# VectorE instead of POOL splits off the low parts of expert 0's weights, and later

**Profiler page.** The page is one execution under the profiler, slowest core; times in us unless marked ns, Lnnn a source line. Parts: engine busy times, 40 slices in busy tenths (PEclk is TensorE's granted clock), DMA queues, the critical chain, the costliest instruction groups (busy, mean ns, idle before and its releaser), DMA issues.

```text
span 214.7 us, 3359 instructions
## 1 busy us (share of the span) xinstructions
PE 159.9 (75%) x1137; PEld 152.5 (71%) x1137; DVE 147.6 (69%) x399; ACT 109.3 (51%) x239; POOL 100.4 (47%) x145
## 2 busy tenths in 40 slices
PE   7750000328985275999999999999999999999910
PEld 7420000317975275999999999999999999999910
DVE  2369679977969721586894994985968949946400
ACT  2184799800161102575785765747757857744100
POOL 3066659950440077100087285483681881804480
PEclk9985555556996567699999999999999999999995
DMA  3999000000222227801945946938849530401340
GB/s 78 314 360 317 3 3 0 0 0 5 98 98 101 101 56 222 305 0 34 338 71 128 347 61 178 296 42 260 235 45 357 128 70 6 51 0 15 37 50 0
DMA packets 18419, 25.82 MB, mean 120 GB/s; under 512 B 6816, under 2 KB 12448, under 8 KB 18400
## 3 DMA queue, kind: packets, MB, share of 16 engines
q1 hardware_dynamic: 14544, 20.53, 28.1%
q0 software_dynamic: 3856, 5.06, 14.2%
HBM read 21.35 MB, written 4.49 MB: 120 GB/s over the span
## 4 chain that ended last, share of the span: by engine, by line
PE 56%; DVE 16%; POOL 9%; issue 7%; DMA 5%; ACT 3%; SPq 1%; POOLq 1%; DVEq 0%; ACTq 0%
PE ps L526 15%; PE ps L489 11%; PE ps L490 11%; PE ps L491 11%; PE ps L480 3%; POOL out L1207 2%; DVE chosen L798 2%; DMA ctx_sb<-in_ctxT 2%; PE ps L536 2%; DMA out<-y,scatter_ids 2%; ACT att L623 2%; DMA xg<-xn_rows,gather_ids 1%; POOL guess L1144 1%; POOL move L1143 1%; DVE oh_lo L912 1%
## 5 line engine op out<-in xcount | busy, mean ns | idle before, releaser
L1207 POOL DMA_INDIRECT out<-y,scatter_ids x24 | 41.9, 1746 | 59.1 <-DVE y L1012 54.3
L489 PE MATMUL ps<-xt_hi,w_hi 128*128 128x288 f32 (+1 forms) x176 | 53.8, 306 | 1.6 <-DVE xt_lo L974 1.6
L491 PE MATMUL ps<-xt_lo,w_hi 128*128 128x288 f32 (+1 forms) x176 | 53.3, 303 | 0.0
L490 PE MATMUL ps<-xt_hi,w_lo 128*128 128x288 f32 (+1 forms) x176 | 53.2, 302 | 0.0
L286 DVE TENSOR_TENSOR w_lo<-raw,w_hi 128x688 fp32r<-128x688 f32 (+2 forms) x42 | 35.1, 849 | 0.2
L489 PEld LDWEIGHTS ps<-xt_hi,w_hi 128*128 128x128 f32 (+1 forms) x176 | 34.0, 193 | 1.7 <-DVE xt_lo L974 1.7
L1197 POOL DMA_INDIRECT xg<-xn_rows,gather_ids x24 | 25.2, 1052 | 20.9 <-DVE gather_ids L960 13.9
L490 PEld LDWEIGHTS ps<-xt_hi,w_lo 128*128 128x128 f32 (+1 forms) x176 | 34.0, 193 | 0.0
L491 PEld LDWEIGHTS ps<-xt_lo,w_hi 128*128 128x128 f32 (+1 forms) x176 | 33.9, 192 | 0.0
L683 ACT CAST w_hi<-raw 128x688 fp32r<-128x688 f32 (+1 forms) x42 | 32.5, 790 | 0.2
L526 PE MATMUL ps<-h_hi,w_hi 128*128 128x288 f32 (+1 forms) x84 | 25.1, 304 | 0.0
(11 more groups left out here) (154 smaller groups left out, 303.2 us busy)
## 6 DMA issues: line engine op xcount, KB each, us to landing
raw<-in_down SPq DMA_DIRECT2D x8, 640.0 KB
raw<-in_gate SPq DMA_DIRECT2D x8, 624.0 KB
raw<-in_up SPq DMA_DIRECT2D x8, 624.0 KB
xn_rows<-xn SPq DMA_DIRECT2D x2, 528.0 KB, 3.0
xs<-in_x SPq DMA_DIRECT2D x1, 1024.0 KB, 6.1
raw<-in_down_rest SPq DMA_DIRECT2D x16, 48.0 KB
raw<-in_gate SPq DMA_DIRECT2D x8, 64.0 KB
raw<-in_up SPq DMA_DIRECT2D x8, 64.0 KB
```

Of the source, the lines that this page charges most:

```text
L489: nc.tensor.matmul(out, hi_w, xt_hi[:, k, :], start=(first and k == 0), stop=False)
L490: nc.tensor.matmul(out, lo_w, xt_hi[:, k, :], start=False, stop=False)
L491: last = nc.tensor.matmul(out, hi_w, xt_lo[:, k, :], start=False, stop=(end and k == KC - 1))
L1207: pool.indirect_dma_start(out=out_rows, in_=y[e % 2][t][:], in_offset=None, out_offset=bass.IndirectOffsetOnAxis(ap=scatter_ids[0:rows, c: ...
```

**Starting point.**

- time, median of 3 runs: 216.6 us (215.48 to 217.07)
- the profiled execution: its own time, its span: 216.46 us, 214.7 us
- PE, DVE, ACT, POOL busy: 159.9, 147.6, 109.3, 100.4 us
- chain that ended last: PE 56%, DVE 16%, POOL 9%, issue 7%, DMA 5%
- `choose` and the mask after it: first instruction, start of the mask: 37.65 us, 48.04 us
- the lists are written; the first gather starts: 75.41 to 75.64 us; 75.78 us
- PE transposes expert 0's tokens; first product: 81.08 us; 83.52 us
- granted TensorE clock 83 to 86, 86 to 89, 89 to 92, 92 to 95 us: 0.50, 0.50, 0.91, 1.00
- mean time between two experts' token transposes, from expert 1 on: 14.8 us

**Computes.**

```python
x = x + attention_map(ctx_512, layernorm(x))   # sim -> top 76 of 256 per row -> sigmoid, symmetrised
x = x + moe(layernorm(x))
# moe: 8 experts, 2 chosen for each of 1024 tokens, H = 256, F = 688
g = einsum('th,efh->etf', xf, gate_w)
u = einsum('th,efh->etf', xf, up_w)
y = einsum('etf,ehf->eth', silu(g) * u, down_w)
out = einsum('te,eth->th', combine, y)
```

**Change tried.** The loop that makes the low parts of expert 0's weights leaves POOL's program. DVE's program gets the same six subtractions (and the one for the rest of the down weights) with the helper that it uses for the other experts: four before `x_lo(0)`, two after it, all behind the lists.

```diff
@@ VectorE, behind the lists
+            for i in range(len(GU_PIECES)):
+                w_low(0, i)
             x_lo(0)
+            for i in range(len(GU_PIECES), NP):
+                w_low(0, i)
             for e in range(E):
                 hidden(e, 0)
@@ POOL, behind ln_bias
-            for i in range(NP):
-                pool.wait_ge(w_hi_ready, i + 1)
-                if i < NP - 1:
-                    split_low(nc.gpsimd, 0, i).then_inc(w_lo_ready, 1)
-                else:
-                    step(split_low(nc.gpsimd, 0, i))
-                    step(split_low_rest(nc.gpsimd, 0))
-                    pool.sem_inc(w_lo_ready, 1)
```

**After the run.** New time over old: 0.9624, so faster.

| | before | after |
|---|---|---|
| time, median (lowest to highest) | 216.25 us (215.48 to 217.07), 4 runs | 211.0 us (207.74 to 213.78), 4 runs |
| ratio after to before | | 0.9624, interval 0.9558 to 0.969 |
| timed again in more rounds | 216.02 us (214.71 to 218.39), 11 runs | 210.46 us (208.07 to 210.89), 6 runs |
| ratio of that timing | | 0.9749, interval 0.9709 to 0.979 |
| the profiled execution: time, span | 216.46 us, 214.7 us | 209.91 us, 208.2 us |

The kernel became faster. The first ratio leaves out the two slowest of the four executions after the change as disturbed, so it gives 8.1 us where the medians of all give 5.25 us. The second timing gives 5.6 us by the medians.

The account below looks back on a forecast made before the run. Between 37.65 and 46.39 us only VectorE's choice of thresholds, slowed by POOL's subtractions, was taken to hold up the mask and all that follows. 216.6 - 6.7 + 0.6 - 0.3 = 210.2 us, taken as 210.3, range 208.3 to 213.0.

Parts of the forecast that it names:

- the clock's share: At the symmetrised sums behind `choose`: PE may be a little warmer, 0.3 us less.
- The main cause: VectorE's threshold choice, 37.65 to 46.39 us: POOL's subtractions contend for on-chip memory; without them 6.7 us less.
- What the move adds: Around `x_lo(0)`: four pieces, 3.5 us, fit VectorE's 6.26 us idle; the rest, about 2 us, precedes the first hidden product.
- The term for slowed gathers: At expert 0's gathers, which gate PE: VectorE's four pieces run beside them; 0.6 us added for two slowed ones.
- The later load of expert 2: Expert 2's weights load 4 to 5 us later against the products, with slack left.
- The way to no gain: Pieces hold up gathers fully (3.5 us), PE stays at 1.2 GHz (about 3 more): 216.4 us; within 1% 0.05, slower 0.02.

**Why the prediction had the cause right and the clock's share wrong.**

**The main cause.** The prediction said that `choose`, eight- and sixteen-element work of VectorE on the path, was held up by POOL's subtractions (the low parts of expert 0's weights), and that taking them away would save 6.7 us. `choose` shrank from 8.74 to 2.18 us, 6.56 us, and nothing else in the profile moved as much. It is shown, not only argued: with POOL's subtractions put back beside an otherwise changed kernel, `choose` took 8.41 us and the kernel 216.53 us, 0.9981 of the kernel before. By instruction the estimate held as well (`wanted` 1.06 us less, `off_squared` 1.32, the eight `chosen` from 5.54 to 1.37 us, 4.17 less against 4.3 forecast).

**What exactly contends.** The prediction said only "for the on-chip memory". The runs narrow it by what POOL reads and writes. With twelve memsets on POOL instead, which read nothing, the two-input instructions took 0.17 and 0.24 us beside them (210.49 us, ratio 0.9751, where `wanted` and `off` had the form with an accumulator), but the plain one-input tensor_scalars waited 5.2 us for the last memset (215.86 us, ratio 0.9915). So the two-input ones wait beside POOL work that reads, and the plain tensor_scalar beside POOL work that only writes too. That the place is a port was not measured. The Trainium skill, SBUF — State Buffer, section "Who interferes with whom", states it so: VectorE shares one pair of ports with GpSimd; an instruction with two inputs in SBUF contends with GpSimd instructions that read, and copy, cast and tensor_scalar in their two-port modes contend with it altogether, though not the form that writes out its accumulator. The traces agree for the forms that ran here (1.49 us beside the subtractions and 0.17 us beside the memsets for `off_squared`; 5.2 us for `wanted`; 0.16 us for the accumulator form beside both); no run here tried a copy or a cast beside POOL.

**What the move adds.** The prediction put VectorE's new work (four low pieces, then `x_lo(0)`, the low part of expert 0's tokens, then two more) into idle time. That held: of 6.26 us idle ahead of `x_lo(0)` 3.25 us are left, and the last pieces end 0.54 us before the first hidden product. The term for slowed gathers, 0.6 us, was too large: of expert 0's three gathers only the third grew, 0.89 to 1.21 us, and PE's first transpose came 6.24 and 6.39 us after the token lists in the two traces of the changed kernel instead of 6.05 us. (The first gather of expert 2 took 1.73 instead of 0.96 us in the first trace; PE wasn't waiting for it.) The later load of expert 2 (issued 1.8 us after the first product instead of 2.6 us before it) made nothing wait: from the first product to the end took 130.05 us with it, and 130.06 us in the kernel without any pieces, whose load was early.

**The step that failed.** It is the share that the sum gave to PE's clock: 0.3 us less, as "PE may be a little warmer at the symmetrised sums", and nothing at expert 0's first products. The runs showed larger terms at both places, and not the same from one execution to the next.

At the sums, PE's idle time ahead of them fell from 4.77 to 0.59 us. Yet in the first trace of the changed kernel its products ran at 1.2 GHz until 47.2 us, 7.1 us after `choose`, while in the kernel before the clock rose 5.6 us after it. From there to the lists it took 29.37 us instead of 28.64, 0.7 us more and not less. In the second trace of the same kernel the clock rose 2.2 us after `choose` and stayed up to 59 us, and the stretch took 27.17 us, 1.5 us less. Read from rows of half a microsecond, six traces of the kernels here keep this order: the clock rose 2.2, 5.6, 6.2, 7.1, 7.6 and 8.3 us after `choose`, and the stretch took 27.17, 28.64, 28.93, 29.37, 29.61 and 29.94 us. What makes the clock rise early or late here stays open.

Expert 0's first products ran at 1.2 GHz for 6.0 us in the kernel before and for 3.2 and 3.1 us in the two traces of the changed one; from the first product to the end it took 131.18, 130.05 and 130.12 us, so 1.1 us less. This isn't a fixed part of the change either: with the twelve memsets and the accumulator form, which kept the gain, they ran so for 6.1 us, and the stretch took 131.11 us.

Rows of busy time (PE, PEld, DVE, ACT, POOL, then granted clock, DMA share, GB/s) show both stretches. The kernel before at the sums, where the clock rises at 52.0 us:

```profile
50.00:53.00 3.00, 3.00 (x16) 2.77 (x15) 1.70 (x5) 0.00 (x0) 0.00 (x0) 0.66 0.03 5
```

The changed kernel, first trace, at the sums and at the first products:

```profile
44.00:47.00 3.00, 3.00 (x12) 2.73 (x12) 1.40 (x4) 0.00 (x0) 0.00 (x0) 0.50 0.02 5
47.00:50.00 3.00, 3.00 (x21) 2.76 (x21) 2.54 (x8) 0.00 (x0) 0.00 (x0) 0.97 0.00 0
...
77.00:80.00 3.00, 1.85 (x8) 1.85 (x9) 2.55 (x4) 0.31 (x2) 2.48 (x2) 0.65 0.22 62
80.00:83.00 3.00, 3.00 (x20) 3.00 (x20) 1.10 (x3) 2.01 (x4) 1.81 (x2) 0.78 0.66 176
83.00:86.00 3.00, 3.00 (x25) 3.00 (x24) 2.63 (x7) 2.86 (x6) 0.00 (x0) 1.00 0.96 311
```

The changed kernel, second trace, at the sums:

```profile
40.00:42.00 2.00, 1.70 (x8) 1.40 (x7) 0.65 (x2) 1.78 (x4) 0.00 (x0) 0.53 0.01 4
42.00:44.00 2.00, 1.72 (x11) 1.61 (x12) 2.00 (x6) 0.00 (x0) 0.00 (x0) 1.00 0.00 0
```

**The size.** The forecast was 6.3 us less, 210.3 us, with a range from 208.3 us. The spans of the kernel before and of the changed kernel's first trace differ by 6.5 us: -6.56 in `choose`, +0.27 ahead of it, +0.73 to the lists, +0.19 to the first product, -1.13 behind it. That this meets the forecast is in part luck, as the two stretches that the clock moves nearly cancel. In the second trace of the changed kernel they add up, and the span is 8.3 us shorter than before: -6.56, -0.13, -1.47, +0.92 and -1.06.

The first timing gives 8.1 us (ratio 0.9624, which makes 208.1 us, just below the range; interval 6.7 to 9.6 us) and the second 5.4 us (0.9749; 4.5 to 6.3 us). The intervals don't meet; the forecast of 6.3 us lies outside the first and at the edge of the second, and `choose`'s 6.56 us lies in neither. The first ratio rests on two executions of the changed kernel, of 209.91 us (the first trace) and of 207.74 us, which has no trace. The latter's mean granted clock was 0.867, near that of the second trace (0.874, 208.07 us) and above that of the first (0.843), so it probably gained in both stretches of the clock; that isn't shown. Executions of the changed kernel reach from 207.74 to 213.78 us, so a handful of them doesn't fix the gain to a microsecond. That VectorE's pieces cost nothing beyond 0.2 to 0.3 us at the gathers is read from the traces only; the kernel without any pieces (208.59 us, ratio 0.9618) is not apart from the changed one by its times.

**The other side.** The way to no gain was that the four pieces hold up the gathers in full, 3.5 us. They didn't: gathers of 0.95 and 1.21 us ran beside the four subtractions, which took 3.28 us. The danger lay in another place: left to POOL but 22 us later, the same subtractions held one plain tensor_scalar of VectorE for 10.56 us and the kernel took 220.42 us, 1.017 of the kernel before.

**What to carry to other kernels.**

Look for VectorE instructions whose time doesn't fit their size and see what POOL runs beside them: with POOL subtracting two SBUF operands, 8- and 16-element instructions took 1.2 to 1.8 us instead of 0.17 and 0.23 us. Here POOL's subtractions held up VectorE's two-input instructions and its plain tensor_scalars, and POOL's memsets only the latter. If such POOL work stands beside a critical chain, give it to VectorE in a stretch where that engine is idle, and look at what it would meet before you shift it on POOL: 22 us later it cost 1.7% of the kernel. Where POOL must work there, the tensor_scalar form with an accumulator output avoided the wait (0.16 us beside subtractions and memsets). And don't book a fixed gain for a warmer PE: the same stretch took 1.5 us less in one execution and 0.7 us more in another.

**What the hardware did that was not expected.**

- A plain tensor_scalar doesn't always get its turn after the POOL instruction that runs. It waited until one subtraction had ended in two traces (`wanted`, 1.23 and 1.24 us), but for all the memsets that followed one another in a third (5.2 us), and for a store and six subtractions in a fourth (10.56 us, where one subtraction is 1.25 to 1.8 us). And right behind the first of these waits, in the kernel before, `off` took 0.16 us at 38.80 us, beside POOL's next subtraction. What decides between them was not tried.
- The work ahead of `choose`, the same in all the kernels here, ends up to 3 us later in one execution than in another (37.5 to 40.5 us), by when the similarities fall to PE's slower level: four products take 1.13 or 2.07 us.
